# The halving add of the scan states as an accumulating transfer begun on GpSimd, with the layers' other transfers on SP

**Profiler page.** The page is one execution under the profiler, slowest core; times in us unless marked ns, Lnnn a source line. Parts: engine busy times, 40 slices in busy tenths (PEclk is TensorE's granted clock), DMA queues, the critical chain, the costliest instruction groups (busy, mean ns, idle before and its releaser), DMA issues. The chain is left out here.

```text
span 4919.4 us, 43429 instructions
## 1 busy us (share of the span) xinstructions
PE 3513.3 (71%) x14146; PEld 2533.5 (51%) x14146; DVE 4173.4 (85%) x4316; ACT 1465.4 (30%) x2513; POOL 169.4 (3%) x271
## 2 busy tenths in 40 slices
PE   7677672757588778779769769868877738655554
PEld 6555562535466556557547547646655526322332
DVE  7999995289999999999999999999999991665554
ACT  5454450143333343333333343333333320000000
POOL 0000000010010010000000000001000000000000
PEclk9888886868899889989889889989988858555555
DMA  6545542231152143243234225215213203999999
GB/s 275 235 180 237 205 203 91 76 123 65 45 197 89 67 161 113 71 139 129 70 126 149 73 84 174 91 45 191 96 66 129 102 13 122 407 423 423 423 423 398
DMA packets 153597, 827.17 MB, mean 168 GB/s; under 512 B 12097, under 2 KB 14273, under 8 KB 139073
## 3 DMA queue, kind: packets, MB, share of 16 engines
q1 hardware_dynamic: 85136, 535.02, 28.8%
q0 software_dynamic: 34480, 138.89, 8.1%
q10 hardware_dynamic: 33792, 151.00, 7.4%
HBM read 640.54 MB, written 184.32 MB: 168 GB/s over the span
## 5 line engine op out<-in xcount | busy, mean ns | idle before, releaser
L1102 DVE TENSOR_TENSOR_SCAN st<-dA,st 128x1152 f32<-128x1152 f32 x384 | 979.2, 2550 | 6.7 <-ACT dA L911 3.8
L911 ACT ACTIVATE dA<-xy,neg_a 128x256 f32<-128x256 f32 x1536 | 649.5, 496 | 819.7 <-DVE st L1102 815.8
L732 PE MATMUL mm_ps<-us,wring 128*128 128x288 f32 x3072 | 789.4, 416 | 73.4 <-DVE us L1133 61.9
L732 PEld LDWEIGHTS mm_ps<-us,wring 128*128 128x128 f32 x3072 | 599.3, 196 | 251.3 <-issue 58.8
L732 PE MATMUL mm_ps<-hid,wring 128*128 128x288 f32 x2304 | 633.2, 434 | 127.9 <-ACT hid L879 57.1
L367 PE MATMUL sums<-xb,st_con 128*128 128x288 f32 x2048 | 535.5, 427 | 205.0 <-DMA xb<-x_dram 205.0
L811 PE MATMUL y_ps<-st,con 128*128 128x288 f32 x1536 | 493.1, 452 | 208.5 <-DVE st L1112 208.3
L732 PEld LDWEIGHTS mm_ps<-hid,wring 128*128 128x128 f32 x2304 | 466.0, 204 | 280.8 <-issue 81.2
L367 PEld LDWEIGHTS sums<-xb,st_con 128*128 128x128 f32 x2048 | 410.3, 201 | 329.8 <-issue 211.3
L1321 DVE TENSOR_TENSOR xa<-xa,acc 128x1152 f32<-128x1152 f32 x256 | 336.4, 1350 | 268.5 <-DMA xa<-x_dram 253.6
L1275 PE MATMUL acc<-ap_spread,turned 9*128 9x288 f32 x2048 | 323.5, 737 | 297.7 <-DVE xa L1321 273.3
(11 more groups left out here) (158 smaller groups left out, 3072.7 us busy)
## 6 DMA issues: line engine op xcount, KB each, us to landing
xb<-x_dram SPq DMA_DIRECT2D x64, 2304.0 KB, 14.1
xa<-x_dram SPq DMA_DIRECT2D x64, 2304.0 KB, 49.1
out_dram<-xa ACTq DMA_DIRECT2D x64, 2304.0 KB, 35.2
wring<-outw_dram SPq DMA_DIRECT2D x128, 768.0 KB, 4.4
wring<-inp_dram SPq DMA_DIRECT2D x96, 768.0 KB, 4.4
wring<-pe_dram SPq DMA_DIRECT2D x48, 1024.0 KB, 4.8
ld<-pr_scratch POOLq DMA_DIRECT2D x64, 576.0 KB, 7.8
bc<-bc_scratch POOLq DMA_DIRECT2D x64, 576.0 KB, 8.5
```

What stands on the lines that cost most here:

```text
L732: ins = pe.matmul(mm_ps[:, k, 0:TOK], lhs(n), rhs(n), start=(n == 0), stop=(n == ksteps - 1))
L911: ins = act.activation(v, d, func, bias=bias, scale=neg_a[:, h, a:a + 1])
L1102: dve.tensor_tensor_scan(buf, dA[:, n % NDA, :], buf, 0.0, ALU.mult, ALU.add).then_inc(dA_free[n % NDA], 1)
```

**Timings so far.**

| | us |
|---|---|
| median of 3 runs | 4924.68 (4922.99 to 4928.85) |
| profiled execution, its own time | 4921.04 |
| its span in the profile | 4919.4 |
| VectorE (DVE) busy | 4173.4 (85%) |
| TensorE (PE) busy | 3513.3 (71%) |
| ScalarE (ACT) busy | 1465.4 (30%) |
| GpSimd (POOL) busy | 169.4 (3%) |

**Task.**

```python
x = x + layer(gn(x))                        # four times
# inside a layer, on 9 tokens per image
tok = pooled(gn(x)) @ pe_w + pe_b           # 2048 -> 768
xs, z = split(layernorm(tok) @ in_w)        # 768 -> 2 x 1536
xc = silu(conv1d_3(xs) + conv_b)
d_r, Bp, Cp = split(xc @ xproj_w)           # 48, 16, 16
delta = softplus(d_r @ dtproj_w + dtproj_b)
s = dA_t * s + dBu_t                        # for each token t, 16 states
y_t = sum over the states of s * Cp_t
y = (y + xc * D_param) * silu(z)
out = resize(y @ out_w)
```

**Modification.** VectorE no longer does the add of the state buffer's halves. For each step GpSimd waits until the states are weighted and begins a transfer within SBUF that adds the second half of the buffer to the first (`accum_op`); TensorE waits for that transfer, and does the sum of step n-2 before the projections of step n, where it did that of step n-1 behind them. All that GpSimd began before goes to SP, in one instruction stream with the loads of the weights: in each slot the weights of the first two chunks come first, then the first loads of the states and pooled sums, then, between the later weights, the stores and the next loads, and at the slot's end the store of B and C and their broadcast. ScalarE's wait before it writes a gate buffer again is now for a signal of VectorE's gate product (`y_read`).

```diff
+        self.at = [n for n, todo in enumerate(self.steps) for e in todo if e in self.chunk]
...
+    y_read = sem("y_read")
-    sc_ready = sem("sc_ready")
+    weighted = sem("weighted")
+    halved = [sem(f"halved{q}") for q in range(NST)]
-    pool_steps = sem("pool_steps")
+    pool_steps, sp_steps = sem("pool_steps"), sem("sp_steps")
...
+            sp.dma_start(con[:], con_d).then_inc(con_full, 16)
+            def after(signal, value):
+                sp.wait_ge(signal, value)
+                sp.sem_inc(sp_steps, 1)
             def finished(t, e):
...
                     return xp_done, 2 * (t.s + 1) + i + 1
                 return mm_done, t.made(kind, i + (kind in ("in", "z")))
+            def load_s(h, c):
+                sp.dma_start(lds[:, c % 2, :], s_d[h, c]).then_inc(s_full[c % 2], 16)
+            def load_pr(h, c):
+                for a, buf in ((1, ldp[c % 2]), (0, ldr[c % 2])):
+                    sp.dma_start(buf.rearrange("p (g n) -> p g n", n=PACK),
+                                 pr_d[h * HG:(h + 1) * HG, :, a, c * PACK:(c + 1) * PACK].rearrange("g p n -> p g n")
+                                 ).then_inc(pr_full[c % 2], 16)
+            def load_first(t, s, h):
+                load_s(h, 0)
+                load_s(h, 1)
+                if t.front is not None:
+                    if t.here is not None:
+                        after(h_ready, s)
+                    load_pr(h, 0)
+                    load_pr(h, 1)
+                    if t.back is not None:
+                        after(yhat_ready, FREE + s - 1)
+                    src = vec_d[t.front] if isinstance(t.front, int) else vec_d[bass.ds(t.front, 1)].rearrange("a p n -> (a p) n")
+                    sp.dma_start(vec[:, h, :], src).then_inc(vec_full, 16)
+            def store_s(t, s, h, c):
+                for k, uses in enumerate(t.used("out", c * JC + JC - 1)):
+                    after(mm_free[k], FREE + uses)
+                sp.dma_start(s_d[h, c], lds[:, c % 2, :]).then_inc(s_stored[c % 2], 16)
+            def load_next(t, s, h, c):
+                if t.back is not None:
+                    after(s_stored[c % 2], ((s - 2) * 2 + c // 2 + 1) * 16)
+                if t.front is not None:
+                    after(r_sum, s * CHUNKS + c + 1)
+                    after(ge_done, s * CHUNKS + c + 1)
+                if c + 2 < CHUNKS:
+                    load_s(h, c + 2)
+                    if t.front is not None:
+                        load_pr(h, c + 2)
+            def state_upto(t, s, h, step, done):
+                for c in range(CHUNKS):
+                    if ("store", c) not in done and step >= CHUNK_STEP[c]:
+                        done.add(("store", c))
+                        if t.back is not None:
+                            store_s(t, s, h, c)
+                    if ("next", c) not in done and step >= SUM_STEP[c]:
+                        done.add(("next", c))
+                        load_next(t, s, h, c)
+            def spread(s, h):
+                after(dbc_ready, s + 1)
+                sp.dma_start(bc_d[h], dbc[RANK:DBC, :]).then_inc(bc_stored, 16)
+                after(bc_stored, (s + 1) * 16)
+                for q in range(NQ):
+                    if not isinstance(s, int) or s > 0:
+                        after(weighted, s * STEPS - NQ + q + 1)
+                    for a in range(2):
+                        r = slice(a * STATE + q * NS, a * STATE + (q + 1) * NS)
+                        sp.dma_start(bc[:, r, :], bc_d[h, r, :].unsqueeze(0).broadcast_to([P, NS, TOK])).then_inc(bc_full[q], 16)
             def run(t):
-                plan = t.plan
+                plan, s, h = t.plan, t.s + 1, 1 - t.h
+                done = set()
+                if t.back is None:
+                    load_first(t, s, h)
                 for n, e in enumerate(plan.chunks):
                     kind, i = e
+                    if n == 2 and t.back is not None:
+                        load_first(t, s, h)
+                    if n >= 2:
+                        state_upto(t, s, h, plan.at[n - 2], done)
                     if e == ("xp", 0):
                         if t.here is not None:
-                            sp.wait_ge(mm_done, t.made("dt", KI - 1))
+                            after(mm_done, t.made("dt", KI - 1))
                         sp.dma_start(dtw[:], row(dt_d, t.front, 0)).then_inc(dtw_full, 16)
                     if n >= 2:
-                        sp.wait_ge(*finished(t, plan.chunks[n - 2]))
+                        after(*finished(t, plan.chunks[n - 2]))
                     elif plan is ENDING:
-                        sp.wait_ge(mm_done, t.products + t.rounds - 2 * (1 - n))
+                        after(mm_done, t.products + t.rounds - 2 * (1 - n))
                     elif plan is not FIRST:
-                        sp.wait_ge(xp_done, 2 * t.s + n + 1)
+                        after(xp_done, 2 * t.s + n + 1)
...
+                state_upto(t, s, h, STEPS, done)
+                if t.front is not None:
+                    spread(s, h)
...
-            pool.dma_start(con[:], con_d).then_inc(con_full, 16)
+            half = NS // 2 * TOK
+            def halve(s, n):
+                v = st[:, n % NST, :]
+                pool.wait_ge(weighted, s * STEPS + n + 1)
-            def move(dst, src):
...
                 pool.sem_inc(pool_steps, 1)
-                return pool.dma_start(dst, src)
...
+                pool.dma_start(v[:, 0:half], v[:, half:2 * half], accum_op=ALU.add).then_inc(halved[n % NST], 16)
             def run(t):
-                state(t, t.s + 1, 1 - t.h)
-                if t.front is not None:
-                    spread(t.s + 1, 1 - t.h)
+                if t.here is not None:
+                    for n in range(STEPS):
+                        halve(t.s, n)
             each_slot(run, pool.Fori)
...
-                pe.wait_ge(sc_ready, s * STEPS + n + 1)
+                pe.wait_ge(halved[n % NST], (s * (STEPS // NST) + n // NST + 1) * 16)
...
                 for n in range(STEPS):
                     if t.front is not None:
                         norm_sums(t.s + 1, 1 - t.h, n)
+                    if t.here is not None and n > 1:
+                        state_sum(t.s, n - 2)
                     for e in t.plan.steps[n]:
                         project(t, e)
-                    if t.here is not None and n > 0:
-                        state_sum(t.s, n - 1)
                 if t.here is not None:
+                    state_sum(t.s, STEPS - 2)
                     state_sum(t.s, STEPS - 1)
             each_slot(run, pe.Fori)
...
-                                act.wait_ge(sc_ready, t.s * STEPS + (m - NZ + 1) * NQ + GATE_STEP + 2)
+                                act.wait_ge(y_read, t.s * KI + m - NZ + 1)
...
-                o.done(dve.tensor_tensor(v, v, bc[:, STATE + q * NS:STATE + (q + 1) * NS, :], ALU.mult))
-            def halve(n):
-                v = st[:, n % NST, :].rearrange("p (n t) -> p n t", t=TOK)
-                o.wait()
-                dve.tensor_tensor(v[:, 0:NS // 2], v[:, 0:NS // 2], v[:, NS // 2:NS], ALU.add).then_inc(sc_ready, 1)
+                dve.tensor_tensor(v, v, bc[:, STATE + q * NS:STATE + (q + 1) * NS, :], ALU.mult).then_inc(weighted, 1)
...
-                o.link(dve.scalar_tensor_tensor(u[:, tile], u[:, tile], 0.5, zs[:, m % NZ, :], ALU.mult, ALU.mult))
+                dve.scalar_tensor_tensor(u[:, tile], u[:, tile], 0.5, zs[:, m % NZ, :], ALU.mult, ALU.mult).then_inc(y_read, 1)
+                dve.wait_ge(y_read, s * KI + m + 1)
...
                         recurrence(s, h, n)
-                        halve(n)
...
-            per = 5 + 4 + 2 + 7 + 2 + KI + KI + STEPS + KI + 9 * (KI // MT) - 1
+            per = 5 + 4 + 2 + 7 + 2 + KI + KI + 9 * (KI // MT) - 1
```

**After the run.** The edit saved 2.3% of the run time.

The changed kernel takes 4810.35 us (median of 4 runs, 4809.34 to 4811.31) against 4923.84 us before (4 runs): 113.5 us less, a ratio of 0.977 (0.975 to 0.979). The span of its profiled execution is 4807.7 us against 4919.4 us.

What follows compares the result with a forecast made beforehand. The prediction took VectorE to set the pace in the layers, busy 2980 of 3270 us. Its terms, 291 - 90 - 50 - 60 = 91 us gained, gave 4834 us, between 4740 and 5030.

Steps and rivals of the forecast that it cites:

- VectorE gives up 384 adds of 758 ns: VectorE in the layers: the change takes 384 adds of 758 ns off it, 291 us in all, the most to gain.
- A third of the gain: Stretches where TensorE is busy throughout beside a full VectorE: a faster VectorE only waits there, 90 us lost.
- The transfer is exposed only at the ends of the eight slots: Slot ends: the last gate needs the last sum, so transfer, its start and sum cost about 6 us each, 50 us.
- Weights come late behind the state loads on SP: Weight loads behind pooled-sum loads in one stream: 4 us of delay, twice in each of seven slots, 60 us.
- The way to the other side: The 384 steps: an accumulating transfer of about 8 us sets the pace, about 5050 us; chance of slower 0.34.

**Why the prediction was right, and where its sum was off.**

The main cause of the 113.5 us gained: VectorE sets the pace of the layers and no longer does 384 adds. With the add left out of the old kernel and nothing in its place (the output then lacks the second half of the states) it took 4773.3 us, 151 less. Moving the other transfers to SP brings another 13 us (that move alone: 4911.4 against 4924.3 us), and the accumulating transfer costs 51 us (the changed kernel without it: 4759.2 against 4810.4 us). 151 + 13 - 51 = 113.

- *VectorE gives up 384 adds of 758 ns, 291 us in all, as the ceiling.* The mechanism held, the size was a little low. From the start of the weighting to the start of what follows the add it was 2.06 us before, and 1.27 us without the add: 0.79 us each, 304 us in all. The row of the add leaves out that the add, which needs the weighting's result, started later behind it than other instructions do.
- *A third of the gain, 90 us, is lost because TensorE is full in some stretches.* Right in kind, too small in size. From first to last scan of the slots the changed kernel gained 177 us of 298, so 121 were lost; some 100 us of that are longer waits of VectorE for output and token products. In steps 10 to 20 of a middle slot TensorE was busy 76.9 of 79.6 us, and the same without any transfer. With one of the two tiles left out of each of TensorE's sums and all transfers kept, the kernel took 65 us less and lost 66 us in place of 121 there. That late transfers hold up TensorE's stream inside the slots is ruled out by the kernel without transfers, whose steps inside the slots took as long. What bounds the steps that still lose with one tile was not tried.
- *The transfer is exposed only at the ends of the eight slots, about 6 us each, 50 us.* Right: 51 us in the total and 58 us in the ends (205 against 147 us), 7 us for each. With the last add of each slot put back on VectorE the kernel took 4771.8 us, 38.5 less. The row behind the 6 us does not fit, though: the prediction took 3.5 us for the transfer, from a store of 576 KB. The transfer took 3.7 us in the median, but the last one of a middle slot took about 8 (begun at 2488.13 us, summed from 2496.59), beside the broadcast and the loads that SP begins there, and 3.5 us in the last slot, where SP begins none. Part of the 8 us was covered by VectorE's work on the step sizes (to 2490.81 us in that slot). That the two differences cancel to nearly 6 us is luck.
- *Weights come late behind the state loads on SP, 60 us.* This is the term that failed. With only the transfers moved to SP, TensorE did wait 58.6 us for the weights of the output product (11.5 before). The prediction added that wait to the time, but VectorE sets the pace there: its waits for output products stayed at 112.6 us (108.3 before), and the kernel became 13 us faster. The step that was missing is to ask who waits for the engine that waits.
- *No term for the rest of the slots' ends.* Both kernels without the add have ends of 147 to 148 us, where 131 less the eight adds (0.79 us each) would be 125: 22 us lost without any transfer. VectorE comes to ScalarE's step sizes earlier and waits for them (31.1 us in the changed kernel against 17.6), and at the two returns of the slot loop it starts later (19.0 us of waits put down to issue against 5.6). What delays it at the loop's returns is open; with the last add of each slot back on VectorE that wait was 9.2 us.
- *The way to the other side, a transfer that takes over 8 us and sets the pace of 384 steps, 5050 us.* The prediction gives no working for the 5050. It did not come: the transfer took 3.4 us at least, 3.7 in the median and 9.3 at most, and steps 10 to 32 of a slot took 173.4 us with the transfers and without them.

The sum in measured terms: 304 (the adds) - 121 (within the slots) - 80 (ends: 58 for the transfer, 22 without it) + 9 (the first scan 4.5 us earlier, what follows the layers 4.6 us shorter) = 112 us of span, as measured. The prediction had 291 - 90 - 50 - 60 = 91. Its three losses that were too small or missing (31 within the slots, 8 and 22 at the ends) make 61 us, and the 60 us for the weights, which cost nothing, met them almost exactly. That the forecast came within 23 us of the gain is luck to this extent.

**What to carry to other kernels.**

When work is taken off the engine that sets the pace, price the gain stretch by stretch against the next engine's own work in each; here ten steps without large products kept all of their 7.9 us, and the 22 steps from the middle of the output products to the end of the token products 5 of 17. Price an instruction by what lies between the starts of its neighbours with and without it, and not by its row alone (0.79 us against 0.76 here). A transfer that replaces an engine's step is free while buffers cover it, and costs its path wherever the pipeline drains, at the length that it has beside the transfers begun there; putting only the last step of each drain back on the engine regained 38.5 of the 51 us. A wait that grows on an engine off the path is not a cost until the pacing engine's own wait grows with it.

**What the runs showed of the hardware.**

An accumulating transfer of 288 KB within SBUF, in 128 rows of 2304 bytes, took 3.7 us from issue to landing in the median, and its issue held GpSimd for 0.85 us, where plain transfers of the kernel before held it for about 0.53 us, those of the pooled sums for 0.89 us. "DMA: Bandwidth & Descriptors" of the Trainium skill, section "Anatomy of one DMA — SWDGE (gpsimd) path", fits a transfer as 2.0 us plus its bytes at 436 GB/s; for this one's 295 thousand bytes an estimate by that page is 2.7 us. The trace does not agree for the accumulating transfer: it measures 3.4 us at the least.

The accumulation loads the DMA engines more than its bytes say. Over the scans of the layers, changed kernel first, then the one without the add (columns: stretch; busy time of PE, PEld, DVE, ACT and POOL; granted clock; DMA share; GB/s):
```profile
994.64:3965.99 2971.35, 2339.19 (x8696) 1735.16 (x8696) 2647.04 (x2353) 1065.20 (x2125) 324.45 (x384) 0.86 0.54 145
```
```profile
994.20:3915.05 2920.85, 2298.55 (x8696) 1716.50 (x8696) 2646.47 (x2353) 1066.13 (x2125) 0.00 (x0) 0.87 0.32 109
```
The engines are busy 0.54 x 2971 = 1604 us against 0.32 x 2921 = 935 us: 670 us, or 1.7 us of all 16 engines for each transfer, 170 GB/s by the bytes moved, where the other traffic has 109 / 0.32 = 340 GB/s. "Collectives: The Full Stack" of the Trainium skill, section "The bandwidth ceiling: the fold count and why AG ≠ RS ≠ AR", says that an add in a transfer needs two source reads for each write and so gets about half the rate; it says so of the reducing phase of a ring between cores. The factor of two here agrees, and the length of the rows is not behind it: single packets of 2304 bytes took 205 ns in the median when they added and plain ones of 1920 bytes 79 ns, 2.2 times as long for each byte. A plain transfer within SBUF was not run, so that the two reads are the cause is not shown.

The store of B and C (36 KB) landed 1.5 us after its issue from SP, against 3.7 us from GpSimd before.
